# Stores of a projection product moved from the sync engine's queue to the scalar engine's queue

**Profiler page.** How to read it: one execution, slowest core, us unless ns; L and a number is a source line. 1 busy time by engine, 2 the same in 40 slices (tenths; PEclk the granted TensorE clock), 3 DMA queues, 4 the chain that set the end, 5 groups by cost and what they waited for, 6 DMA issues and landing times.

```text
span 1519.9 us, 22055 instructions; the slowest of 8 cores (1504.4 to 1519.9 us)
## 1 busy us (share of the span) xinstructions
PE 1417.6 (93%) x6976; PEld 637.8 (42%) x6976; DVE 706.0 (46%) x1342; ACT 623.0 (41%) x878; POOL 279.9 (18%) x247
## 2 busy tenths in 40 slices
PE   4777877999999999999999999999999999998998
PEld 2433323444444444443444444444444344443443
DVE  3867644464345534463436434653456343522222
ACT  6765455525542453434342554245343534301110
POOL 3665440121003100211013100310021002120220
PEclk9989998999999999999999999999999999999999
DMA  9799997957944699549965798462444427777672
GB/s 208 192 150 165 128 130 143 205 178 173 179 139 126 189 169 180 148 122 211 175 164 153 182 168 176 126 201 91 114 137 121 129 75 208 216 230 212 182 236 106
DMA packets 78879, 248.30 MB, mean 163 GB/s; under 512 B 12592, under 2 KB 12976, under 8 KB 75184
## 3 DMA queue, kind: packets, MB, share of 16 engines
q1 hardware_dynamic: 50896, 181.16, 41.6%
q0 software_dynamic: 27152, 65.28, 29.4%
q10 hardware_dynamic: 720, 0.46, 0.1%
HBM read 275.43 MB, written 54.79 MB: 217 GB/s over the span
## 4 chain that ended last, share of the span: by engine, by line
PE 80%; DMA 8%; DVE 3%; issue 3%; ACT 3%; POOL 1%; ACTq 0%; SPq 0%; DVEq 0%; POOLq 0%
PE psF L709 21%; PE psF L692 18%; PE psF L689 18%; PE psX L582 8%; DMA ssm<-big 4%; PE psX L645 3%; DMA big<-w_b 3%; PE psX L614 2%; PE psX L633 2%; PE psF L633 2%; DMA big<-x 1%; PE psF L559 1%; PE psX L722 1%; PE psF L683 1%; ACT tmp L931 1%
## 5 line engine op out<-in xcount | busy, mean ns | idle before, releaser
L709 PE MATMUL psF<-big 128*128 128x512 bf16 (+1 forms) x1408 | 340.6, 382 | 2.0 <-DMA big<-w_b 2.0
L689 PE MATMUL psF<-stgF,big 128*128 128x512 bf16 x1344 | 318.6, 380 | 11.3 <-DMA big<-w_b 7.3
L692 PE MATMUL psF<-stgF,big 128*128 128x512 bf16 x1344 | 319.8, 381 | 0.0
L1275 DVE SCALAR_TENSOR_TENSOR big<-psF,cols,gel 128x512 bf16<-128x512 f32 (+1 forms) x176 | 132.0, 750 | 360.9 <-PE psF L692 255.4
L931 ACT ACTIVATE tmp<-psX,ebias 128x1024 bf16<-128x1024 f32 (+3 forms) x152 | 159.0, 1046 | 153.6 <-PE psX L614 152.8
L961 ACT ACTIVATE gel<-psF,cols 128x512 bf16<-128x512 f32 x168 | 114.5, 682 | 242.5 <-PE psF L689 241.8
L709 PEld LDWEIGHTS psF<-big 128*128 128x128 bf16 (+1 forms) x1408 | 125.9, 98 | 179.6 <-issue 60.2
L692 PEld LDWEIGHTS psF<-stgF,big 128*128 128x128 bf16 x1344 | 132.3, 98 | 160.9 <-issue 4.2
L689 PEld LDWEIGHTS psF<-stgF,big 128*128 128x128 bf16 x1344 | 128.9, 98 | 157.3 <-issue 16.6
L1244 DVE TENSOR_TENSOR tmp<-tmp,mask 128x256 bf16<-128x256 bf16 (+1 forms) x152 | 54.3, 358 | 211.3 <-ACT tmp L931 210.9
L1476 POOL TENSOR_SCALAR ri<-ss 128x8 f32<-128x8 f32 x64 | 16.4, 256 | 657.9 <-DVE ss L1201 657.9
(11 more groups left out here) (131 smaller groups left out, 1334.9 us busy)
## 6 DMA issues: line engine op xcount, KB each, us to landing
big<-w_b SPq DMA_DIRECT2D x336, 256.0 KB
big<-w_b SPq DMA_DIRECT2D x64, 672.0 KB
wq<-wqo_b SPq DMA_DIRECT2D x25, 1024.0 KB, 6.4
w_b<-w1p POOLq DMA_DIRECT2D x8, 2752.0 KB, 77.0
w_b<-w2p POOLq DMA_DIRECT2D x4, 2752.0 KB, 43.3
big<-x SPq DMA_DIRECT2D x16, 512.0 KB, 7.2
wq<-x POOLq DMA_DIRECT2D x4, 2048.0 KB, 18.4
out<-wq POOLq DMA_DIRECT2D x16, 512.0 KB, 3.9
```

Source lines behind the costliest of these rows:

```text
L689: ins = t.matmul(k.psF[0:ln, b + 1, :], w[:, (8 + kt) * ln:(9 + kt) * ln], k.stgF[:, f % 2, kt, :], start=kt == 0, stop=kt == 7)
L692: ins = t.matmul(k.psF[0:ln, b, :], w[:, kt * ln:(kt + 1) * ln], k.stgF[:, f % 2, kt, :], start=kt == 0, stop=kt == 7)
L709: ins = t.matmul(k.psF[:, m % 2, :], k.wring(n)[0:ln, j * 128:(j + 1) * 128], k.hid(j)[0:ln, :], start=j == 0, stop=j == NJ - 1)
L1275: v.scalar_tensor_tensor(k.hid(j)[0:ln, :], k.psF[0:ln, 2 * (j % 2), :], k.cols[0:ln, col:col + 1], k.gel[0:ln, j % 2, :], ALU.add, ALU.mu ...
```

**Timings so far.**

| | before |
|---|---|
| time, median of 3 runs | 1529.13 us (1525.59 to 1664.22) |
| profiled execution, its time | 1521.46 us |
| its span (slowest core) | 1519.9 us |
| spans of the 8 cores | 1504.4 to 1519.9 us |
| TensorE matmul busy | 1417.6 us (93%) |
| VectorE busy | 706.0 us (46%) |
| ScalarE busy | 623.0 us (41%) |
| GpSimd busy | 279.9 us (18%) |
| chain that ended last | PE 80%, DMA 8%, of it `ssm` stores 4% |

**Computes.**

```python
x = L0_attn_x                                    # [8, 2048, 1024]
xn = _layernorm(x)
# SSM branch: scan over time, then a 1024 x 1024 projection (the "SSM product")
ah = tanh(a); y[t] = ah * y[t-1] + b * xn[t]
ssm = einsum('btd,ed->bte', y, w_out) + b_out
# two transformer layers (windowed attention, then a gated feed-forward of width 2730)
z = xn
for l in range(2):
    z = z + local_attention(shift(z), window=512) @ wo[l]
    h = layernorm(shift(z)); a_, g_ = split(h @ w1[l] + b1[l])
    z = z + (a_ * gelu(g_)) @ w2[l] + b2[l]
return x + ssm + z
```

**Modification.** The 16 store requests leave the sync engine's program and are put into the scalar engine's program. The request for block tb stands behind the first copy of block tb + 1, that is, one copy past the block's own second copy; the last block's stands directly behind its second copy.

```diff
-def sp_ssm_store(k, s, tb):
-    s.wait_ge(k.a_ys, 2 * tb + 2)
-    s.dma_start(out=k.d_ssm[tb * 128:(tb + 1) * 128, :], in_=k.sso(tb)).then_inc(k.st_ssm[tb % 2], 16)
...
     sp_tab(k, s, 2)
-    for tb in range(NT):
-        sp_ssm_store(k, s, tb)
...
+def act_ssm_store(k, a, tb):
+    a.wait_ge(k.a_ys, 2 * tb + 2)
+    a.dma_start(out=k.d_ssm[tb * 128:(tb + 1) * 128, :], in_=k.sso(tb)).then_inc(k.st_ssm[tb % 2], 16)
...
         if b >= 16:
             act_ys(k, a, b - 16)
+            if b >= 18 and b % 2 == 0:
+                act_ssm_store(k, a, (b - 18) // 2)
...
-    for n in (6, 7):
-        act_ys(k, a, n)
+    act_ys(k, a, 6)
+    act_ssm_store(k, a, 2)
+    act_ys(k, a, 7)
...
         if b < 22:
             act_ys(k, a, 8 + b)
+            if b % 2 == 0:
+                act_ssm_store(k, a, 3 + b // 2)
...
     act_ln_apply(k, a, 0, 7)
+    act_ssm_store(k, a, 14)
     act_ys(k, a, 30)
     act_ys(k, a, 31)
+    act_ssm_store(k, a, 15)
```

**Outcome.** New time over old: 1.0135, so slower.

The changed kernel is slower, by less than 2%: 1547.44 us (median) against 1529.13 us, and the ratio of its runs to those of the kernel before is 1.0135, 95% interval 1.0116 to 1.0155. On 1529.13 us that is 20.6 us (17.7 to 23.7). Runs in which the cores of one die were held at a lower clock are left out of every ratio here, so a ratio need not be that of two medians.

What follows compares the result with a forecast made beforehand. The kernel was taken to be bound, where the change acts, by the landing of stores with two buffers. Store requests spreading over 154 us in place of 118 (+36), with the sync engine about 1 us sooner, summed to about +34: 1563 us, range 1543 to 1585.

Steps and rivals of the forecast that it cites:

- One store in flight, about 13 us per block: SSM product stores after the change: each requested only when the one before has landed, 12 us landing, 1 copy and issue.
- The latency is not made by its neighbour: Before the change, the store requested at 169.94 us had its queue nearly to itself and still took 13.82 us.
- The way out that was named: Not slower, near 1530 us, if a store alone on its own queue lands in about 6 us; within 2% had 0.33.
- From 138 to 250 us that gives about 9 blocks in place of 14. The other seven: Store requests: nine blocks at about 13 us under weight rounding, seven at about 6: 154 us in place of 118, +36.
- The w2 rounding is requested later, which moves the load but does not remove it: GpSimd's queue: rounding of the w2 weights starts later but still loads the DMA engines; no size given.
- The sync engine free about 1 us sooner: Sync engine's program, at the first weight loads: it can start them about 1 us earlier.
- The sum and the chances: Whole kernel: about +34 us, 1563 us; faster by over 2% 0.04, within 2% 0.33, slower by over 2% 0.63.

**Why the prediction was right in its mechanism and too high in its size.**

**The main cause.** The changed kernel loses 20.6 us because only one store of the SSM product is in flight at a time, while a store takes 12.7 us to land beside GpSimd's rounding of the weights. The request for a block stands behind the first copy of the next block, and with two buffers that copy waits for the landing of the store just ahead. With the stores left on the sync engine and only that one-copy delay added, the ratio to the kernel before was 1.0170 (1.0136 to 1.0204), against 1.0135 for the change itself. With the stores on the scalar engine and the delay taken out, it was 1.0015 (0.9988 to 1.0042). With the change as it is and a third buffer, it was 0.9973 (0.9957 to 0.9989).

**One store in flight, about 13 us per block: right.** In the trace of the changed kernel the six stores from 137.78 us on follow each other end to end and take 14.2, 11.3, 14.1, 12.6, 12.9 and 10.6 us. The spacing of their requests to the next is (214.33 - 137.78)/6 = 12.8 us.

**"The latency is not made by its neighbour": right, though the row it was read from is weaker than it was taken to be.** The store of the kernel before that was requested at 169.94 us was said to have its queue nearly to itself. The next one was requested at 177.41 us, so it was alone for 7.5 of its 13.8 us. The changed kernel shows the point: alone, a store took 12.7 us beside the rounding, about the 11.9 us that stores took in pairs before.

**The way out that was named, a store alone on its own queue landing in about 6 us: it did not happen.** Alone on the scalar engine's queue a store took 12.7 us in the median while GpSimd's queue was 96.1% busy. The Trainium skill, "DMA: Bandwidth & Descriptors", section "Issuing engines are not separate DMA queues", says that requests of all engines run on the same 16 DMA engines, and that issuing from several engines saves only the issuing sequencer's time. The trace agrees: with requests directly behind their own copies, the scalar engine's queue gave a median landing of 12.2 us against 11.9 us from the sync engine's, and the same time (ratio 1.0015).

**The step that failed: "From 138 to 250 us that gives about 9 blocks in place of 14. The other seven" at 6 us each.** The weight rounding, the load beside the stores, was taken to last 112 us and to hold about nine spacings (from one request to the next). Seven more at 6 us made 112 + 42 = 154 us from the first request to the last, or 36 us over the 118 us of before. Measured on the profiled core were 141.4 us, or 23.4 more. Both paces were about right (13 and 6 us): eight spacings under the load came to 76.6 + 22.6 = 99.2 us, 12.4 each, and the other seven to 42.2 us, 6.0 each. The count was too high by one loaded spacing, 12.4 us, for two reasons:

- Sixteen requests have fifteen spacings, and the 118 us measured before also held fifteen. Nine and seven make sixteen; with fifteen the sum would have been 112 + 36 = 148 us.
- The load came out shorter. Before, from the first store request at 138.0 us, it lasted without a gap until 208.5 + 42.5 = 251.0 us, 113 us. After, the rounding of w1 landed at 122.2 + 92.5 = 214.7 us and the half of w2 took 26.7 us, so the load lasted 76.9 + 26.7 = 103.6 us from the first request at 137.8 us. With that length the same paces give 103.6 + 6.6 x 6.0 = 143 us. In the mean of the eight cores the load lasted 105.6 us against 111.4. On the profiled core the queue had 10.5 MB left to move from 138 us on in place of 10.9, and moved it at 101 GB/s in place of 97; what makes these two differ stays open.

**"The w2 rounding is requested later, which moves the load but does not remove it": right as far as it goes.** Before, the half of w2 was requested at 208.5 us, while w1 was still being rounded (until 123.7 + 104.0 = 227.7 us). After, the slower product put its request at 228.2 us, 13.5 us behind the end of w1, and on the other cores the gap was 10 to 15.5 us. In that gap the GpSimd queue had a share of 0.7% and three stores landed in 2.0 us each. The gap itself only moves the load: the half of w2 took 26.7 us from its request after, and 251.0 - 227.7 = 23.3 us from the end of w1 before. What the prediction did not see is that the whole load becomes shorter.

**The sync engine free about 1 us sooner: right, and small.** Its first weight load went out 0.5 us ahead of the last store request in place of 0.6 us behind it. The start of the feed-forward on that core still moved by 22.6 us, from 262.6 to 285.2 us.

**The sum and the chances.** 1563 us was forecast, 34 us more; 20.6 us more were measured, and 1547 us lies near the low end of the stated range. The direction was right. Most of the chance (0.63) stood on a loss above 2%, and the loss was 1.35%; with eight loaded spacings instead of nine the same sum gives about 22 us, inside 2%.

**What to carry to other kernels.**

A request that is moved behind another instruction of the same engine's program inherits every wait of that instruction. Before moving a store, write down how many may be in flight by buffer count and program order together. Here, directly behind the block's own copies, it is as many as there are buffers, two; behind the next block's first copy it is one less. One buffer more (ratio 0.9973) or a request directly behind its own data (1.0015) gives the overlap back. Where a transfer's latency comes from a background load, forecast the load's own timetable under the change too, and count spacings, not requests.

**What the runs showed of the hardware.**

A store's time to land went with the load of the other queue and not with its neighbour on its own queue: 12.7 us alone and about 12 us with a second one in flight, beside a GpSimd queue at 96% or 89%, and 2.0 us with that queue empty. The store's own packets needed about the same DMA time either way: 6.2% of 76 us for six stores under the load, 0.8 us each, and 14.5% of 14 us for three stores without it, 0.7 us each. So the ten microseconds between are not the store's own transfer time. While a store was under way, by the packet counts, 3772 x 12.7/76 = 630 packets of GpSimd's queue went by beside the store's own 144 (432 packets in 214 to 228 us for three stores). By what rule the packets take turns is not shown.

Overlapping stores were nearly free for that load. In the kernel before, with up to two in flight, GpSimd's queue moved 10.92 MB in the 113 us from 138 to 251 us, 97 GB/s; in the changed kernel, with one, it moved 7.64 MB in the 76 us from 138 to 214 us, 101 GB/s.

A request on the scalar engine went out while the copy ahead of it was still running: the copy at 190.45 us ran 0.60 us, and the request behind it began at 190.52 us (the same 0.07 to 0.08 us at 152.15, 163.55, 203.56 and 214.33 us).
